# Keys first, a fixed attention step pattern, VectorE's loop boundary moved, and unread products at the change of batch

### What does this kernel compute?

```python
def L0_attn(x):            # gated linear attention, 8 heads of 64, a decay per head
    q, k, v = phi(x @ W_Q.T), phi(x @ W_K.T), x @ W_V.T
    # per token: S = g*S + k v^T; z = g*z + k; y = (q S) / (q z + eps)
    return (y * sigmoid(x @ W_g_w.T + W_g_b)) @ W_O.T
def L0_ffn(x):             # xr, xk mix x with the token before
    return sigmoid(xr @ W_r.T) * (square(relu(xk @ W_k.T)) @ W_v.T)
def L1_attn(x):            # softmax attention, 16 query heads of 16, 4 key heads
    scores = einsum('bghnd,bhsd->bghns', q, k)
    return einsum('bghns,bhsd->bghnd', softmax(scores / 4), v) @ Wo + bo
def L1_ffn(x):             # 256 -> 1024 -> 256
    h = x @ W1 + b1
    return relu(h + c * sin(theta + 0.1 * h)) @ W2 + b2
x = layernorm(x + L0_attn(x)); x = layernorm(x + L0_ffn(x))
x = layernorm(x + L1_attn(x)); x = layernorm(x + L1_ffn(x))
```

### Which lines change?

- `pk` comes ahead of `pq`. SyncE stores and reloads the keys of a half ahead of storing its queries. After the first half only one query buffer is filled, and the three others after the second half's keys have been stored (one of them ahead of the second half's query store, two behind it).
- The maxima among the feed-forward keys start at key 4 and no longer at key 10, and a `w2` key counts 0.45 of a hidden key in their spreading.
- In the attention, the maxima are no longer spread by weights: each step of four scores has three fixed places for them, and `av`, `ot` and `tr` have fixed places too.
- VectorE's loop body begins and ends behind `("dv", NU - 2)` and no longer at the change of turn. The order of its work is the same.
- `idle` keys make TensorE do products of `ident` with `w_f2` into bank 3 that nothing reads: two behind the first transposes of x, one each behind the last `ot`, the last `tr` and the last `at`.

```diff
--- before.py
+++ after.py
@@ -27,7 +27,7 @@
 NU = 2 * KV
 SLOTS = 6
 WIDE = 3
-MX_START = 10
+MX_START = 4
 KROWS = 3 * HD
 KSTACK = KROWS + 2
 LN_EPS = 1e-5
@@ -49,6 +49,7 @@
     def project(h):
         if h == 0:
             o.extend(("xt", h, k) for k in range(KD))
+            o.append(("idle", "xt", 2))
             o.extend([("nb_last", 6), ("nb_last", 7)])
         for p in range(NP0):
             o.extend([("q", h, p), ("k", h, p)])
@@ -106,8 +107,8 @@
                 o.extend(("mix", 1, j) for j in range(4))
     o.append(("nb", 1, 7))
     for h in range(2):
+        o.append(("pk", h))
         o.extend(("pq", h, m) for m in range(KD))
-        o.append(("pk", h))
         if h == 0:
             o.extend(("x2", 1, k) for k in range(KD))
         o.extend([("pv", h), ("bo", h), ("stack", h)])
@@ -144,22 +145,38 @@
 
     first_half = {(KV, 3): [("at", 0, 0)], (KV + 1, 0): [("at", 0, 1)], (KV + 1, 2): [("wo", 0)]}
     first_half.update({(KV + 2 + n // 3, 0 if n == 3 else 2 * n - 2): [("wo", n), ("nb", 3, n - 1)] for n in range(1, TT)})
-    main = []
+    rest = spread(range(WIDE, NU))
+
+    def piece():
+
+        if rest:
+            o.append(rest.pop(0))
+            if o[-1][0] == "mt" and rest:
+                o.append(rest.pop(0))
+
     for u in range(NU):
         for c in range(TT):
-            for h in range(GR):
-                main.append(("s", u, c, h))
-                last = (u, c - 1) if c else (u - 1, TT - 1)
-                if last[0] >= 0 and h in (1, 3):
-                    main.append(("av", *last, h // 2))
-                if u:
-                    main.extend({(0, 3): [("ot", u - 1)], (1, 1): [("tr", u - 1)]}.get((c, h), []))
-                if h == 0:
-                    main.extend(first_half.get((u, c), []))
-    end = main.index(("s", NU - 1, 0, 0)) - 8
-    merge(main[:end], spread(range(WIDE, NU)))
-    o.extend(main[end:] + [("av", NU - 1, TT - 1, 0), ("av", NU - 1, TT - 1, 1), ("ot", NU - 1), ("tr", NU - 1)])
+            last = (u, c - 1) if c else (u - 1, TT - 1)
+            o.append(("s", u, c, 0))
+            o.extend(first_half.get((u, c), []))
+            o.append(("s", u, c, 1))
+            if u and c == 1:
+                o.append(("tr", u - 1))
+            piece()
+            if last[0] >= 0:
+                o.append(("av", *last, 0))
+            o.append(("s", u, c, 2))
+            piece()
+            o.append(("s", u, c, 3))
+            if last[0] >= 0:
+                o.append(("av", *last, 1))
+                if c == 0:
+                    o.append(("ot", u - 1))
+            piece()
+    o.extend([("av", NU - 1, TT - 1, 0), ("av", NU - 1, TT - 1, 1), ("ot", NU - 1), ("idle", "ot", 1), ("tr", NU - 1)])
+    o.append(("idle", "dv", 1))
     o.extend(("at", 1, k) for k in range(KD))
+    o.append(("idle", "at", 1))
     for t in range(TT, NT):
         o.append(("wo", t))
         if t < NT - 1:
@@ -210,7 +227,7 @@
 
 
 
-WEIGHT = {"h0": 1.0, "h": 1.0, "w20": 1.0, "w2p": 1.0, "w2": 1.0, "s": 0.7, "av": 1.0, "tr": 0.5}
+WEIGHT = {"h0": 1.0, "h": 1.0, "w20": 0.45, "w2p": 0.45, "w2": 0.45}
 
 
 class Turn(NamedTuple):
@@ -484,7 +501,7 @@
             if k == "kf":
                 return "kr", 2 * key[1] + key[2] + 1
             if k in ("pq", "pk"):
-                return "parts", 3 * key[1] + (key[2] if k == "pq" else 2) + 1
+                return "parts", 3 * key[1] + (1 + key[2] if k == "pq" else 0) + 1
             if k == "pv":
                 return "v1", key[1] + 1
             if k == "mx":
@@ -591,19 +608,24 @@
 
                         h = key[1]
                         cut = slice(h * HALF, (h + 1) * HALF)
-                        sp.wait_ge(S["parts"], at(b, "parts", 3 * (h + 1)))
+                        sp.wait_ge(S["parts"], at(b, "parts", 3 * h + 1))
                         sp.dma_start(k_dram[:, :, cut].rearrange("i p n -> p i n"), k_parts[:, :, cut].bitcast(F32)).then_inc(S["k_out"], 16)
-                        for i in range(2):
-                            sp.dma_start(q_dram[i, :, cut].rearrange("(m p) n -> p m n", p=P), q_parts[:, i, :, cut].bitcast(F32)).then_inc(S["q_out"], 16)
                         sp.wait_ge(S["k_out"], at(b, "k_out", 16 * (h + 1)))
                         for i, part in enumerate((0, 0, 1)):
                             row = 64 * h + HD * i
                             sp.dma_start(k_stack[row:row + HD, :, :].bitcast(F32),
                                          k_dram[part, :, cut].rearrange("(k d) n -> d k n", d=HD)).then_inc(S["ks"], 16)
+                        if h == 1:
+                            fill_queries(b, 1)
+                        sp.wait_ge(S["parts"], at(b, "parts", 3 * (h + 1)))
+                        for i in range(2):
+                            sp.dma_start(q_dram[i, :, cut].rearrange("(m p) n -> p m n", p=P), q_parts[:, i, :, cut].bitcast(F32)).then_inc(S["q_out"], 16)
                         if h == 0:
                             sp.wait_ge(S["q_out"], at(b, "q_out", 32))
-                            for u in range(4):
-                                fill_queries(b, u)
+                            fill_queries(b, 0)
+                        else:
+                            fill_queries(b, 2)
+                            fill_queries(b, 3)
                     elif key == ("s", 0, 0, 0):
 
                         if b.part == "loop":
@@ -933,8 +955,8 @@
                 v.memset(st[:, 10:11], 0.0)
                 v.bn_aggr(st[:, 6:8], st[:, 0:6]).then_inc(S["ln_stat"], 1)
 
-            def turn(b):
-                for key in orders[b.part]:
+            def turn(b, keys):
+                for key in keys:
                     k = key[0]
                     if k == "xt":
                         _, h, kd = key
@@ -1029,7 +1051,7 @@
                         norm_stats(b, 8 + n, prod[:, t % 2, :], xs[:, n, :], key)
                     elif k in ("pq", "pk"):
 
-                        i = 3 * key[1] + (key[2] if k == "pq" else 2)
+                        i = 3 * key[1] + (1 + key[2] if k == "pq" else 0)
                         (src,) = full(dve, b, key)
                         h = key[1]
                         cut = slice(h * HALF, (h + 1) * HALF)
@@ -1131,10 +1153,18 @@
                         v.tensor_scalar((xs if key[1] < 2 else xf)[:, n % 8, :], ln_x[:, n % 2, :], ln_s[:, n % 2, 6:7], ln_s[:, n % 2, 8:9],
                                         ALU.subtract, ALU.mult).then_inc(S["ln_done"], 1)
 
-            turn(Turn(0, "first"))
+            def until(keys):
+
+                i = keys.index(("dv", NU - 2)) + 1
+                return keys[:i], keys[i:]
+
+            head, tail = until(order)
+            turn(Turn(0, "first"), until(orders["first"])[0])
             with dve.Fori(1, NB) as i:
-                turn(Turn(i, "loop"))
-            turn(Turn(NB, "last"))
+                turn(Turn(i - 1, "loop"), tail)
+                turn(Turn(i, "loop"), head)
+            turn(Turn(NB - 1, "loop"), tail)
+            turn(Turn(NB, "last"), orders["last"])
 
         @block.tensor
         def _(pe):
@@ -1189,6 +1219,10 @@
                         pe.wait_ge(S["div"], at(b, "div", KV * (h + 1)))
                         take(pe, b, key)
                         flip(key, [attn[:, h * TT + t, kd * P:(kd + 1) * P] for t in range(TT)])
+                    elif k == "idle":
+
+                        for _ in range(key[2]):
+                            mm(bank[3], ident[:], w_f2[:, 0:2, :].rearrange("p a n -> p (a n)"), start=True, stop=True)
                     elif k in ("g", "v"):
                         _, h, t = key
                         take(pe, b, key)
@@ -1283,13 +1317,13 @@
                         product(o[:, D:2 * D], [(k_act[:, kd, ts], w_ffn[:, 2, kd, :]) for kd in range(KD)]).then_inc(fills(key), 1)
                     elif k == "pq":
                         _, h, m = key
-                        pe.wait_ge(S["x2"], at(b, "x2", 2 * h + 2))
                         take(pe, b, key)
                         product(bank[plan[key][0][0]],
                                 [(w_q1[:, kd, m * P:(m + 1) * P], x2T[:, kd, h * HALF:(h + 1) * HALF]) for kd in range(KD)])\
                             .then_inc(fills(key), 1)
                     elif k == "pk":
                         h = key[1]
+                        pe.wait_ge(S["x2"], at(b, "x2", 2 * h + 2))
                         take(pe, b, key)
                         product(bank[plan[key][0][0]][0:64, :],
                                 [(w_vk1[:, kd, 64:128], x2T[:, kd, h * HALF:(h + 1) * HALF]) for kd in range(KD)]).then_inc(fills(key), 1)
```

### Where does the old version spend its time?

How to read it: one execution, slowest core, us unless ns; L and a number is a source line. 1 busy time by engine, 2 the same in 40 slices (tenths; PEclk the granted TensorE clock), 3 DMA queues, 4 the chain that set the end, 5 groups by cost and what they waited for, 6 DMA issues and landing times.

```text
span 7534.0 us, 118500 instructions
## 1 busy us (share of the span) xinstructions
PE 6499.3 (86%) x35072; PEld 3558.1 (47%) x35072; DVE 4841.8 (64%) x9707; ACT 3671.8 (49%) x4871; POOL 1217.1 (16%) x1824
## 2 busy tenths in 40 slices
PE   7698888988889888898888988889888998888988
PEld 5255363543635436364353634536345363453633
DVE  5656658566575665756667566675656756567575
ACT  3353735536354363544635446354453644536345
POOL 2012021120201202012030120302102021020212
PEclk9799999999999999999999999999999999999989
DMA  1302111021110201103011030110302103011020
GB/s 42 53 7 39 25 37 27 7 44 22 36 24 7 50 16 36 24 7 54 12 36 24 7 54 12 36 24 7 59 8 36 25 9 57 8 36 27 18 45 7
DMA packets 153101, 208.10 MB, mean 28 GB/s; under 512 B 31216, under 2 KB 75248, under 8 KB 152432
## 3 DMA queue, kind: packets, MB, share of 16 engines
q1 hardware_dynamic: 152432, 199.78, 14.8%
HBM read 136.76 MB, written 58.72 MB: 26 GB/s over the span
## 4 chain that ended last, share of the span: by engine, by line
PE 42%; issue 33%; POOL 9%; DVE 8%; ACT 2%; DVEq 1%; POOLq 0%; ACTq 0%
PE banks L1146 13%; PE bank L1349 10%; PE bank L1317 6%; DVE neg L1065 5%; PE banks L1337 4%; POOL r L714 4%; PE bank L1146 3%; PE bank L1255 2%; POOL ln_s L698 2%; PE banks L1157 1%; ACT r L834 1%; PE bank L1253 1%; POOL xf L708 1%; POOL xs L703 1%; POOL ln_s L696 1%
## 5 line engine op out<-in xcount | busy, mean ns | idle before, releaser
L834 ACT ACTIVATE r<-banks 128x1024 f32<-128x1024 f32 x2048 | 2007.2, 1024 | 691.0 <-PE banks L1337 688.2
L1065 DVE TENSOR_REDUCE neg<-bank 128x1 f32<-128x512 f32 x2560 | 1647.2, 686 | 541.2 <-PE bank L1317 522.5
L1349 PE MATMUL bank<-r,v_aug 128*32 128x512 f32 x8192 | 1125.7, 624 | 11.1 <-ACT r L834 10.2
L1057 DVE TENSOR_REDUCE neg<-bank 128x1 f32<-128x1024 f32 x768 | 917.1, 1223 | 153.4 <-PE bank L1317 143.3
L1368 PE MATMUL banks<-r_a,w_f 128*128 128x512 f32 x1024 | 565.0, 660 | 332.9 <-DVE r L1112 332.5
L696 POOL TENSOR_TENSOR ln_s<-ln_s,cols 128x1 f32<-128x1 f32 x512 | 131.4, 257 | 3951.8 <-DVE ln_s L934 3951.8
L1381 PE MATMUL banks<-w_f,r 128*128 128x256 f32 x2048 | 586.7, 414 | 24.9 <-ACT r L751 14.3
L854 ACT ACTIVATE r<-banks,cols 128x512 f32<-128x512 f32 x256 | 172.7, 681 | 617.7 <-DMA k_scratch<-k_parts 322.4
L714 POOL TENSOR_TENSOR r<-r 128x512 f32<-128x512 f32 x256 | 326.4, 1275 | 901.2 <-DVE r L1103 901.2
L1381 PEld LDWEIGHTS banks<-w_f,r 128*128 128x128 f32 x2048 | 362.9, 196 | 177.2 <-issue 107.5
L1368 PEld LDWEIGHTS banks<-r_a,w_f 128*128 128x128 f32 x1024 | 177.3, 200 | 525.3 <-DVE r L1112 366.4
(11 more groups left out here) (167 smaller groups left out, 11265.3 us busy)
## 6 DMA issues: line engine op xcount, KB each, us to landing
q_scratch<-q_parts SPq DMA_DIRECT2D x64, 512.0 KB, 9.7
q_first<-q_scratch SPq DMA_DIRECT2D x192, 128.0 KB, 4.9
q_second<-q_scratch SPq DMA_DIRECT2D x192, 128.0 KB, 6.1
q_own<-q_scratch SPq DMA_DIRECT2D x192, 128.0 KB, 12.0
q_late<-q_scratch SPq DMA_DIRECT2D x192, 128.0 KB, 6.6
xs<-x SPq DMA_DIRECT2D x64, 256.0 KB, 2.7
out<-xf SPq DMA_DIRECT2D x32, 512.0 KB, 3.2
k_stack<-k_scratch SPq DMA_DIRECT2D x96, 128.0 KB, 4.1
```

Of the source, the lines that this page charges most:

```text
L834: a(probs[:, 4 * (c % 2) + h, :], ps03[:, lo:lo + 2, :].rearrange("p a n -> p (a n)"), ACT.Exp, scale=1.0 / HD ** 0.5).then_inc(S["p"], 1)
L1057: last = v.tensor_reduce(neg[:, u % 2, n:n + 1], ps47[:, lo:lo + 2, :].rearrange("p a n -> p (a n)"), AX.X, ALU.max, negate=True).then_inc ...
L1065: v.tensor_reduce(neg2[:, n, r:r + 1], src, AX.X, ALU.max, negate=True).then_inc(S["mx"], 1)
L1349: last = mm(bank[7][32 * h:32 * h + 32, :], v_aug[:, TT * r + c, u % KV, :], probs[:, 4 * (c % 2) + h, r * HALF:(r + 1) * HALF], start=(c ...
```

### What were the times without the change?

| | |
|---|---|
| time, median of 3 | 7524.81 us (7524.66 to 7537.35) |
| profiled execution, its own time | 7535.86 us |
| its span | 7534.0 us |
| TensorE (PE) busy | 6499.3 us, 86% |
| VectorE (DVE) busy | 4841.8 us, 64% |
| ScalarE (ACT) busy | 3671.8 us, 49% |
| GpSimd (POOL) busy | 1217.1 us, 16% |
| mean granted TensorE clock | 0.947 |
| waits of TensorE's L1368 (hidden tiles) for VectorE's L1112 | 332.5 us in 49 |
| waits of ScalarE's L854 for the store k_scratch<-k_parts | 322.4 us in 15 |
| waits of VectorE's L1085 for TensorE's L1157 | 284.3 us in 32 |

### What happened to the run time?

Change in run time: -4.2%.

The kernel after takes 7210.06 us (median of four, 7196.98 to 7217.66), the kernel before 7524.74 us (four runs): a ratio of 0.9575, 95% interval 0.9559 to 0.9592, or 315 us less. The profiled execution has a span of 7205.9 us.

What follows compares the result with a forecast made beforehand. Stages have different limits: feed-forward waits on the late keys' store, and TensorE sets attention's pace. 15 turns x (12 + 3.6 + 1.5 + 2) = 287 us, taking 7525 to about 7230; predicted 7225 us, range 7110 to 7320.

Steps and rivals of the forecast that it cites:

- The feed-forward stage starts late: Feed-forward stage: keys' store first with six fills ahead; TensorE's 19.45 us wait falls to some 8, 12 us gained per turn.
- The early maxima lie more densely on VectorE: Hidden tiles: VectorE's same reductions, bunched more densely, give back part of the gain; 12 us per turn counted.
- VectorE's boundary, moved into an idle stretch: Change of batch: hiding VectorE's 3.83 us loop boundary, for which TensorE waits 5.74 us, gains 3.6 us per turn.
- The unread products: First projections: they fill waits of about their own length; if they keep the clock up, 1 to 2 us gained.
- The even attention pattern: Attention, where TensorE sets the pace: same products in an even pattern may save 2 us of small waits per turn.
- The fixed pattern could put products where their exponentials aren't ready: Attention: 0.7 us lost in each of 32 steps, 22 us a turn, about 7570 us; slower given 0.03.
- Fifteen turns: Batch loop: the sum multiplies the per-turn gains 12 + 3.6 + 1.5 + 2 by 15 turns, giving 287 us.

### Why was the prediction right, and which terms were off?

The prediction forecast 7225 us (7110 to 7320); 7210 us was measured. The main cause is the order of SyncE's transfers: with the keys projected, stored and reloaded first, and nothing else changed, the kernel takes 7285.03 us, 240 to 250 us less of the 315. With everything but keys first it takes 7497.16 us, 287 us more than the changed kernel.

- *The feed-forward stage starts late because the keys' store is issued behind 24 fills; with keys first TensorE stands some 8 us and 12 us a turn are gained.* The mechanism is right. The store is issued behind six fills and lands 5.0 us later, not 14.2; TensorE waits 8.31 us and not 19.45, and the stretch of the hidden tiles fell by 10.3 us. That the wait came out at 8 us is partly luck. Two and a half hidden tiles take TensorE 4.3 us, so with `k_stack` 10 us behind the first of them, as the prediction had it, the wait would have been under 6 us; the store left 2.6 us late and `k_stack` was in use 12.9 us behind it. And a wait that falls from 19.45 to 8 us can't give 12 us and lose part of them again: the term was slightly too large by its own numbers.
- *The early maxima lie more densely on VectorE and give part of the gain back.* This is the step that failed, though its size hardly shows in the sum. Early maxima do cost time: with the maxima begun late again the kernel takes 7148.61 us, 61 us less than the changed kernel. But the cost is TensorE's wait. Begun at key 4, the first maximum stands ahead of `k_stack` with two and a half tiles done; begun at key 10, TensorE first fills its four banks, and then waits 4.9 us, not 8.3. Over 14 turns the longest waits have means of 7.8 and 4.2 us, and outside them the stretch has 100.6 us with early and 100.5 us with late maxima (99.3 us before the change), so no cost of denser work on VectorE shows. The new weights were undone together with the start, so their shares are not separated.
- *VectorE's boundary, moved into an idle stretch, is worth 3.6 us.* The mechanism is right: the gap of 3.83 us ahead of the low parts is gone and lies in a wait of 14 us. With the boundary put back the change of batch takes 3.5 us longer, but the kernel 7299.76 us, 90 us or 6.3 us a turn more: behind the wait the projections run at the lower clock for a while (1.6 us), and 1.7 us come among the hidden tiles, which is not explained.
- *The unread products bring 1 to 2 us a turn in the first projections.* This is the term that was sized worst. Without them the kernel takes 7294.21 us, 84 us more (5.2 us a turn), most of it outside the projections: 2.1 us among the hidden tiles, 1.6 in the scores, 1.7 to the last `wo`, 0.6 in the projections, less 0.9 at the change of batch, where they lengthen TensorE's work. The mean granted clock falls from 0.968 to 0.954. The Trainium skill (TensorE: Matmul & The Clock Gate, "What's actually happening") describes a clock that is released by activity and falls back when TensorE idles, between 1.2 and 2.4 GHz; the traces agree: around the last unit and its projection the granted share was 0.87 without the unread products and 1.00 with them.
- *The even attention pattern may save 2 us of small waits.* It saved 4.2 us a turn; with the old order put back the kernel takes 7300.66 us. Small waits are the lesser part of it: in the turns shown TensorE's idle time among the scores fell by 0.8 us, and its busy time from 156.5 to 150.9 us for the same products, while the stretch's mean clock went from 0.94 to 0.97.
- *The fixed pattern could put products where their exponentials aren't ready.* This way to a slower kernel did not come about: TensorE waited 32 us in all for the exponentials before and after.
- *Fifteen turns.* 19.1 us a turn were forecast and 19.9 measured. The first turn gained 25.5 us too, which the sum left out. The terms give 287 us and so 7238 us, where the prediction wrote about 7230 and then forecast 7225.

Why did the sum come out within 28 us although single terms were off by a factor of two or three? The parts aren't additive. Taken out of the changed kernel one at a time, the boundary, the unread products and the attention order cost 90, 84 and 91 us, 265 us together; with all three added to keys first alone, the maxima left late, the kernel gains 136 us (7285.03 to 7148.61). The time spent at the lower clock, worked out from the span and the mean clock of each profiled execution, goes the same way: the three removals add 123, 210 and 108 us to it, 441 us together, and the common addition takes 153 us away. So these parts guard in part against the same falls of the clock, and a term worked out from waits alone, as the prediction did, was nearer to what a part brings together with the others than to what its removal costs. Two things stay open. The removals were made with early maxima and the addition with late ones, so some of the overlap can be with the maxima's start and not between the three. And which stretch each pair shares isn't shown. That the errors of the terms cancelled to within 1 us a turn is luck.

### What carries over to other kernels?

A short store that an engine waits for has to be issued ahead of bulk loads that nobody needs yet; look in the queue's own timeline for what was issued in front of it, and price it by issue and landing. When that wait shrinks, check what had been scheduled to suit it: here work brought forward stood in front of data that had not landed, and leaving it where it was is 61 us faster. Judge small pieces that keep TensorE fed both by adding and by removing them, since several of them may buy the same clock.

### What did the runs show of the hardware?

The store of 256 KB landed 5.0 us behind its issue with six fills ahead of it, 14.2 us with 24 ahead, and 3.7 us with none ahead.

VectorE's loop boundary costs 3.4 to 3.9 us a turn in which the trace shows the engine waiting for nothing. The Trainium skill (Runtime: NRT & Kernel Launch, "Instruction fetch mechanics") says that a taken branch to instructions outside the loaded window waits for them to be fetched; a gap of this kind fits that, but no run here shows the fetch itself.

TensorE's granted clock fell at waits of a few microseconds. Behind the wait of 3.2 us at the change of batch, products took 0.63 us in place of 0.39; in a stretch of 27 us whose longest wait was 1.73 us the granted share was 0.87. The unread products (160 instructions, 0.43 us apart, some 69 us in all) stand mostly in such waits, and the kernel is 84 us faster with them.
